# A new beginning for an attention kernel: bias columns, a power operation, two context buffers

**Trace summary.** One profiled execution on the slowest core, in us unless ns is written; L12 is line 12 of the kernel. 1 busy time (PEld: TensorE's weight loads), 2 busy tenths in 40 slices (PEclk: granted clock), 3 DMA queues, 4 the chain that ended last, 5 costly groups with the idle time before them and its releaser, 6 DMA issues.

```text
span 324.2 us, 11954 instructions
## 1 busy us (share of the span) xinstructions
PE 276.7 (85%) x4695; PEld 213.3 (66%) x4695; DVE 247.0 (76%) x708; ACT 196.5 (61%) x418; POOL 174.4 (54%) x354
## 2 busy tenths in 40 slices
PE   3546537487999999999999999999999998999994
PEld 2523223346686868686868686868686877888782
DVE  8556498677689898989898989898989777565111
ACT  1317432639296868686868686868686865343440
POOL 8336164637266666666666666666767563220211
PEclk9999987669699999999999999999999999999998
DMA  5713988949587978787969697969693949210111
GB/s 168 188 18 88 203 183 204 253 90 244 112 210 188 220 178 222 179 209 189 224 172 230 168 228 172 235 161 240 164 246 90 257 100 248 56 38 4 38 34 32
DMA packets 56431, 52.55 MB, mean 162 GB/s; under 512 B 6196, under 2 KB 43960, under 8 KB 56376
## 3 DMA queue, kind: packets, MB, share of 16 engines
q1 hardware_dynamic: 56376, 51.79, 66.4%
HBM read 9.05 MB, written 4.19 MB: 41 GB/s over the span
## 4 chain that ended last, share of the span: by engine, by line
PE 34%; DVE 31%; issue 14%; ACT 14%; POOL 3%; DMA 1%; POOLq 0%; DVEq 0%; ACTq 0%
PE O L821 8%; DVE bstat L566 8%; DVE nmax L700 6%; ACT XN L455 5%; ACT VB L487 4%; DVE kspread L693 4%; PE T L808 4%; PE bankA L932 4%; PE bankC L885 4%; PE bankC L909 3%; PE S L836 3%; DVE qk L681 3%; DVE meanvar L577 2%; ACT E L467 2%; PE bankA L917 2%
## 5 line engine op out<-in xcount | busy, mean ns | idle before, releaser
L700 DVE TENSOR_REDUCE nmax<-S 128x8 f32<-128x512 f32 x128 | 87.2, 686 | 20.8 <-PE S L836 19.7
L467 ACT ACTIVATE E<-T 128x512 f32<-128x512 f32 x128 | 75.8, 593 | 39.3 <-PE T L808 30.5
L821 PE MATMUL O<-VB,E 128*64 128x18 f32 x2048 | 81.5, 212 | 2.4 <-DVE ON L712 2.2
L821 PEld LDWEIGHTS O<-VB,E 128*64 128x64 f32 x2048 | 71.1, 138 | 18.2 <-issue 15.0
L808 PE MATMUL T<-QS,KS 100*128 100x64 bf16 x1024 | 51.6, 195 | 3.7 <-ACT E L467 3.7
L836 PE MATMUL S<-KS,QS 96*64 96x128 bf16 x1024 | 52.3, 228 | 2.5 <-DVE nmax L700 2.5
L393 POOL TENSOR_TENSOR qk_res<-qk,parts 128x512 f32<-128x512 f32 x32 | 37.1, 1159 | 29.4 <-ACT parts L475 29.4
L836 PEld LDWEIGHTS S<-KS,QS 96*64 96x64 bf16 x1024 | 34.7, 112 | 24.5 <-issue 18.1
L808 PEld LDWEIGHTS T<-QS,KS 100*128 100x128 bf16 x1024 | 39.1, 98 | 10.8 <-ACT E L467 5.2
L475 ACT ACTIVATE parts<-qk 128x512 bf16<-128x512 f32 x32 | 20.1, 627 | 42.0 <-DVE qk L681 42.0
L693 DVE COPY kspread<-parts 64x512 bf16<-64x512 bf16 x96 | 41.2, 429 | 5.7 <-POOL parts L401 2.2
(11 more groups left out here) (89 smaller groups left out, 363.4 us busy)
## 6 DMA issues: line engine op xcount, KB each, us to landing
KS<-kspread SPq DMA_DIRECT2D x96, 256.0 KB, 4.5
QS<-parts SPq DMA_DIRECT2D x96, 128.0 KB, 4.4
C<-in_ctx_dram SPq DMA_DIRECT2D x16, 256.0 KB, 3.7
X<-in_x_dram SPq DMA_DIRECT2D x16, 256.0 KB, 4.2
out_dram<-Y SPq DMA_DIRECT2D x16, 256.0 KB, 2.8
QS<-nmaxT SPq DMA_DIRECT2D x16, 32.0 KB
KS<-head_ones SPq DMA_DIRECT2D x16, 16.0 KB
wss<-in_L_xcond_Wss_q_dram SPq DMA_DIRECT2D x1, 128.0 KB
```

Source lines behind the costliest of these rows:

```text
L467: nc.scalar.activation(E[:, j % 2, :], T_ps[j % 2][:, :], ACT.Exp, scale=SCALE).then_inc(exp_done[j], 1)
L700: nc.vector.tensor_reduce(nmax[:, :, j, :].rearrange("p h n -> p n h"), S_ps[j % 2][:, :].rearrange("p (n h k) -> p n h k", n=NP, h=2), AX ...
L821: ins = nc.tensor.matmul(O_ps[half][64 * b:64 * b + 64, at:at + VC], E[:, j % 2, (2 * n + b) * L:(2 * n + b + 1) * L], VB[ring][:, 2 * n + ...
```

**Old kernel.**

| what | value |
|---|---|
| median time (326.36 to 327.14) | 326.39 us |
| time of the profiled execution | 325.96 us |
| its span in the profile | 324.2 us |
| TensorE matmul busy | 276.7 us (85%) |
| VectorE busy | 247.0 us (76%) |
| ScalarE busy | 196.5 us (61%) |
| GpSimd busy | 174.4 us (54%) |
| mean granted TensorE clock | 0.96 |

**Task.**

```python
def ada_ln(x, c, W_ss, b_ss):                 # eps 1e-5
    h = (x - mean(x)) / sqrt(var(x) + eps)
    scale, bias = split(silu(c) @ W_ss + b_ss, 2)
    return (1 + scale)[:, None, :] * h + bias[:, None, :]

# x, ctx: (128, 64, 128); cond: (128, 128); 16 heads of 8
xq, xkv = ada_ln(x, cond, Wss_q, bss_q), ada_ln(ctx, cond, Wss_kv, bss_kv)
q = (xq @ Wq + bq).reshape(B, 64, 16, 8)
k, v = split((xkv @ Wkv + bkv).reshape(B, 64, 2, 16, 8))
attn = softmax(einsum('bqhd,bkhd->bhqk', q, k) / sqrt(8.0))
y = x + einsum('bhqk,bkhd->bqhd', attn, v).reshape(B, 64, 128) @ Wp + bp
```

**Patch.**

- The bias vectors are loaded as columns (one element to a partition) and not turned by matmuls; `Wp` is loaded last of the weights.
- The inverse root is one power operation on GpSimd, in a chain of four operations; the guess on VectorE and the Newton rounds go.
- The ones in `VB` are written by GpSimd, and the row of ones in `KS` goes in one transfer per buffer, behind all loads, where it was four.
- In the filling steps the queries' transposes go through bank T0, `cT` has two buffers, the next group's context is transposed and scaled inside the step, and the lowest key spread of groups 0 and 1 moves into the next step.

```diff
-    NEWTON = 3
-    GUESS = 4
-    LINKS = 1 + 4 * NEWTON + 1
-    MAGIC = 0x5F3759DF
+    LINKS = 4
...
-        cT = sb("cT", [P, COLS])
+        cT = sb("cT", [P, 2, COLS])
...
-            sp.dma_start(row_bss[:, 0, :], bss_q.unsqueeze(0)).then_inc(ss_in, 16)
-            sp.dma_start(row_bss[:, 1, :], bss_kv.unsqueeze(0)).then_inc(ss_in, 16)
-            sp.dma_start(wp[:, :], Wp).then_inc(w_in, 16)
+            sp.dma_start(col_bss[:, 0:2], bss_q.rearrange("(a h) -> h a", a=2),
+                         allow_slow_non_contiguous=True).then_inc(bias_in, 16)
+            sp.dma_start(col_bss[:, 2:4], bss_kv.rearrange("(a h) -> h a", a=2),
+                         allow_slow_non_contiguous=True).then_inc(bias_in, 16)
             sp.dma_start(wq[:, :], Wq).then_inc(w_in, 16)
             sp.dma_start(wkv[:, :], Wkv).then_inc(w_in, 16)
-            sp.dma_start(row_bq[:, :], bq.unsqueeze(0)).then_inc(w_in, 16)
-            sp.dma_start(row_bkv[:, :], bkv.unsqueeze(0)).then_inc(w_in, 16)
-            for g in range(1, RING):
+            sp.dma_start(C[:, 1], c_g[1]).then_inc(c_first[1], 16)
+            sp.dma_start(X[:, 1], x_g[1]).then_inc(x_first[1], 16)
+            sp.dma_start(col_b[:, 0:1], bq.rearrange("(hp r o) -> r hp o", r=R, o=1),
+                         allow_slow_non_contiguous=True).then_inc(col_in, 16)
+            sp.dma_start(col_b[:, 1:2], bkv[0:H].rearrange("(hp r o) -> r hp o", r=R, o=1),
+                         allow_slow_non_contiguous=True).then_inc(col_in, 16)
+            sp.dma_start(col_b[:, 2:3], bkv[H:2 * H].unsqueeze(1),
+                         allow_slow_non_contiguous=True).then_inc(col_in, 16)
+            for g in range(2, RING):
                 sp.dma_start(C[:, g], c_g[g]).then_inc(c_first[g], 16)
                 sp.dma_start(X[:, g], x_g[g]).then_inc(x_first[g], 16)
+            sp.dma_start(wp[:, :], Wp).then_inc(wp_in, 16)
             sp.dma_start(bp_all[:, :], bp.partition_broadcast(P)).then_inc(bp_in, 16)
-            sp.wait_ge(ones_ready, 2)
+            sp.wait_ge(ones_ready, 1)
             for i in range(RING):
-                for r in range(4):
-                    sp.dma_start(KS[i][SROWS + r:SROWS + r + 1, :, :, :],
-                                 head_ones[64 * (r % 2):64 * (r % 2) + HP, :, :, :]).then_inc(kones_in, 16)
+                sp.dma_start(KS[i][SROWS:AROWS, :, :, :],
+                             head_ones[2 * HP:6 * HP, :, :, :]).then_inc(kones_in, 16)
...
+            nc.gpsimd.memset(eps_all[:, :], EPS).then_inc(const_ready, 1)
+            nc.gpsimd.memset(minus_half[:, :], -0.5).then_inc(const_ready, 1)
             nc.gpsimd.memset(minus_one[:, :], -1.0).then_inc(const_ready, 1)
-            nc.gpsimd.memset(three_halves[:, :], 1.5).then_inc(const_ready, 1)
             nc.gpsimd.memset(unit[:, :], 1.0).then_inc(const_ready, 1)
-            pool.wait_ge(const_ready, 3)
...
+            pool.wait_ge(const_ready, 4)
...
+            def root_links(g):
+                r = g % RING
+                pool.wait_ge(meanvar_ready, g + 1)
+                nc.gpsimd.tensor_tensor(var_eps[:, :], meanvar[:, r, :, 1], eps_all[:, :], ALU.add).then_inc(root[0], 1)
+                nc.gpsimd.tensor_tensor(minus_mean[:, :], meanvar[:, r, :, 0], minus_one[:, :],
+                                        ALU.mult).then_inc(root[1], 1)
+                pool.wait_ge(root[0], g + 1)
+                nc.gpsimd.tensor_tensor(rstd[:, r, :], var_eps[:, :], minus_half[:, :], ALU.pow).then_inc(root[2], 1)
+                pool.wait_ge(root[1], g + 1)
+                pool.wait_ge(root[2], g + 1)
+                nc.gpsimd.tensor_tensor(shift[:, r, :], minus_mean[:, :], rstd[:, r, :], ALU.mult).then_inc(root[3], 1)
             nc.gpsimd.memset(kspread[:, :, :, :, :].bitcast(fp32), 0.0).then_inc(kspread_zero, 1)
-            for v in VB:
+            def clear_values(i):
+                v = VB[i]
                 nc.gpsimd.memset(v[:, :, :, :], 0.0).then_inc(vb_zero, 1)
-            root_links(0, (1, 0), 0, LINKS)
-            root_links(1, (2, 1), 0, LINKS)
-            pool.wait_ge(bp_in, 16)
+                pool.wait_ge(vb_zero, i + 1)
+                nc.gpsimd.memset(v[0:64, :, :, DH:HC], 1.0).then_inc(vb_ready, 1)
+                pool.wait_ge(vb_ready, 2 * i + 1)
+                nc.gpsimd.memset(v[64:128, :, :, HC + DH:VC], 1.0).then_inc(vb_ready, 1)
+                pool.wait_ge(vb_ready, 2 * i + 2)
+            clear_values(0)
+            clear_values(1)
+            root_links(0)
+            clear_values(2)
+            root_links(1)
+            clear_values(3)
...
-                links(0, 2)
                 rest(1)
-                links(2, 4)
                 rest(0)
-                links(4, 6)
-                links(6, 8)
-                links(8, 10)
-                links(10, 12)
+                if norm and maxima:
+                    root_links(t + 3)
                 last_part(1)
-                links(12, LINKS)
                 last_part(0)
+                if t == -2:
+                    root_links(2)
...
-                    flat = nmax[:, :, :, :].rearrange("p h j n -> p (h j n)")
-                    nc.gpsimd.tensor_tensor(nmax_b[:, 0, :], flat, unit[:, :], ALU.mult).then_inc(nmax_hi, 1)
+                    each = nmax[:, :, :, :].rearrange("p h j n -> p h (j n)")
+                    ones = unit[:, :].rearrange("p (h c) -> p h c", h=2)
+                    nc.gpsimd.tensor_tensor(nmax_b[:, :, 0, :], each, ones, ALU.mult).then_inc(nmax_hi, 1)
                     pool.wait_ge(nmax_hi, t + 1)
-                    nc.gpsimd.tensor_tensor(nmax_b[:, 1, :], flat, nmax_b[:, 0, :],
+                    nc.gpsimd.tensor_tensor(nmax_b[:, :, 1, :], each, nmax_b[:, :, 0, :],
                                             ALU.subtract).then_inc(nmax_lo, 1)
...
+                if t < -1:
+                    normalised_c()
+                    normalised_x()
...
+                if t == -1:
+                    normalised_c()
...
+                if t == -1:
+                    normalised_x()
...
-            def guess_link(g, groups, i):
...
-            nc.vector.memset(ones_row[:, :], 1.0).then_inc(ones_ready, 1)
-            nc.vector.memset(head_ones[:, :, :, :].bitcast(fp32), 0.0).then_inc(cond_dve, 1)
...
+            for h2 in range(2):
+                nc.vector.memset(head_ones[32 * h2:32 * h2 + 32, :, h2, :], 1.0)
+                ins = nc.vector.memset(head_ones[32 * h2:32 * h2 + 32, :, 1 - h2, :], 0.0)
+            ins.then_inc(ones_ready, 1)
...
-            for i in range(GUESS):
-                guess_link(0, (1, 0), i)
+            dve.wait_ge(bias_in, 16 * 2)
+            nc.vector.tensor_scalar(col_bss[:, 0:4:2], col_bss[:, 0:4:2], 1.0, None, ALU.add).then_inc(bss_ready, 1)
+            dve.wait_ge(bss_ready, 1)
+            dve.wait_ge(ada_done, 1)
+            nc.vector.tensor_tensor(ada[:, :, :], C_ps[:, :].rearrange("p (a b) -> p a b", a=4),
+                                    col_bss[:, :].unsqueeze(2).to_broadcast([P, 4, B]),
+                                    ALU.add).then_inc(ada_ready, 1)
             dve.wait_ge(w_in, 16 * N_W)
-            for dst, src in ((wq_r, wq[:, :]), (wk_r, wkv[:, 0:H]), (row_bq_r, row_bq[:, :]),
-                             (row_bk_r, row_bkv[:, 0:H])):
+            for dst, src in ((wq_r, wq[:, :]), (wk_r, wkv[:, 0:H])):
                 ins = nc.vector.tensor_copy(dst[:, :].rearrange("i (r hp) -> i r hp", r=R),
                                             src.rearrange("i (hp r) -> i r hp", r=R))
             ins.then_inc(w_ready, 1)
-            dve.wait_ge(bias_done, 1)
-            nc.vector.tensor_copy(col_bias[:, :], A_ps[:, B:B + 7]).then_inc(bias_ready, 1)
...
+            def group_stats(g, inputs, n0):
                 for half in range(2):
-                    row_stats(g, g, C, c_in, NP, half)
-                for half in range(2):
...
+                    row_stats(g, g, inputs, None, n0, half)
+            group_stats(1, C, NP)
+            group_stats(1, X, 0)
+            await_row_stats(1)
+            mean_and_variance(1)
             dve.wait_ge(fb_done, 1)
+            dve.wait_ge(col_in, 16 * 3)
             nc.vector.tensor_tensor(fb[:, :, :], A_ps[:, 0:3 * B].rearrange("p (a b) -> p a b", a=3),
-                                    col_bias[:, 4:7].unsqueeze(2).to_broadcast([P, 3, B]),
+                                    col_b[:, :].unsqueeze(2).to_broadcast([P, 3, B]),
                                     ALU.add).then_inc(fb_ready, 1)
-            for i in range(GUESS):
-                guess_link(1, (2, 1), i)
             dve.wait_ge(fb_ready, 1)
             dve.wait_ge(ada_ready, 1)
+            group_stats(2, C, NP)
             dve.wait_ge(kspread_zero, 1)
-            dve.wait_ge(vb_zero, RING)
-            for v in VB:
...
-                def spread(part, ready):
...
+                def spread(part, ready, g):
```

(188 more changed lines are left out.)

26 lines of the change are left out of this document (7 added, 19 removed).

**Estimate beforehand.** Bound before the loop by a chain of short steps on several engines, then by a cycle through VectorE, TensorE and ScalarE. 326.4 - 14 (up to the third group's bias) - 4 (steady steps) = 308 us, range 301 to 316.

**Outcome.** New time over old: 0.9536, so faster.

The changed kernel took 311.1 us, the kernel before 326.98 us beside it: ratio 0.9536, 95% interval 0.9502 to 0.957. It is 16 us faster by these medians, and the forecast of 308 us with its range of 301 to 316 us held.

A forecast was written before the change was run, and what follows sets the result against it.

The forecast's parts named there:

- The beginning: Before the first scaled context: bias columns, a four-operation root and moved statistics bring that scaling from 20.35 to about 13 us, 7 us less.
- The steady steps: In 13 loop steps: the guess, about 0.6 us, leaves VectorE; 7 us at most, half counted, 4 us.
- The filling steps: From first scaled context to the third group's bias: 33.0 us become an estimated 24 us.
- the allowance for transfers: Up to the third group's bias: transfers fully busy from 30 to 40 us, so 14 us counted, not 16.
- The rival for the long second filling step: Second filling step, few-bytes run: engines at half clock set it; bias near 39.8 us, ratio 0.957 to 0.960; no chance given.
- The way to slower: GpSimd power operation and column loads: 0.7 us more in 13 steps, no gain ahead, about 335 us; slower 0.05.

**Why the prediction was right, and which term was too large.**

The main cause is the shorter start. With everything of the change in place the third group's query bias comes at 42.32 us instead of 53.36, and 11.0 of the 13.3 us that the profiled span lost are gone by then. By runs that had the parts one after another, they are: the root in the steady steps 3.6 us, the beginning ahead of the first scaled context 8.0 us, the filling steps 2.8 us, together 14.4 us (326.89 to 312.51 us in those runs). Forecast were 4, 7 and 7 us: the beginning gave a little more, and the filling much less.

- **The beginning, forecast 7 us: right.** The forecast was that without the seven bias matmuls, the long root chain and half of one group's statistics the first context would be scaled at about 13 us instead of 20.35. It was scaled at 12.76 us, and with the old filling steps put back on the new beginning the kernel kept it (12.87 us) and took 315.31 us, 8.0 us less than with the new root alone (323.29 us). Which of these pieces gave how much wasn't tried.
- **The steady steps, forecast 4 us: right.** The forecast was that taking the guess, 0.6 us a step, off VectorE would bring about half of it back, since TensorE was nearly full. With only the root of the loop replaced the step went from 16.05 to 15.76 us and the kernel from 326.89 to 323.29 us. The other half doesn't return: with the root moved off the chain of waits that it stood on, the step stayed at 15.79 us, with TensorE busy 95 of 100 us.
- **The filling steps: the mechanism was right, the size was not.** The forecast said that from the first scaled context to the third group's bias 33 us would become 24 by the engines alone; it then took 2 us off for transfers, so 7 us of gain were counted. It became 42.32 - 12.76 = 29.6 us, a gain of 3.4 us, and with the old filling steps put back the kernel took 2.8 us more. With an eighth of the bytes in the stacks of the first two groups the same stretch took 25.6 us. So of the 3.6 us that the forecast missed, 1.6 are in the engines' part (25.6 instead of 24) and 2.0 in the allowance for transfers, which cost 4.0 us. The cause is a wait: measured from one group's key bias to the next, the first filling step shrank from 12.95 to 7.75 us, and the second grew from 13.09 to 16.09 us, because its parts may only be overwritten when the stacks of the group before have landed. VectorE waited 4.0 us and ScalarE 5.5 us for that; with few bytes both waits vanished, and the kernel took 307.90 us, some 5 us less. The transfers' price varies from run to run: two more recordings of the same filling steps took 26.9 and 27.3 us, with VectorE waiting 2.4 and 3.2 us for the stack.
- **The rival for the long second filling step, TensorE's half clock from 30 to 40 us,** falls for the most part: the third key product took 2.08 us at that clock, but 2.05 us in the kernel before, whose clock was at 0.50 there too; the transposes ahead of it took 1.11 us instead of 0.60. With idle TensorE kept occupied the granted clock from 30 to 40 us rose from 0.50 to 0.83, and the kernel took 313.04 us as against 312.51. That run is no clean zero for the clock: the key product came down to 1.56 us, but 1.03 us of added work stood in front of it.
- **A slip of reading.** The forecast called 53.36 us the third key bias; it is the query bias, and the key's was at 51.27. The difference taken from it, 14 us, measured 11.0 like for like (key: 11.5).
- **The way to slower, a power operation of several microseconds and late columns: not met.** The power operation took 1.64 to 1.72 us, and the four operations of the first root 2.3 us (7.47 to 9.80) where the fourteen on GpSimd before took 4.0 (8.07 to 12.10). The late first steps didn't come, and the first bias columns were there when VectorE asked for them (it used them at 7.23 us, behind its own statistics).
- **Not tried alone:** the row of ones in four transfers instead of sixteen. The sixteen held the issuing queue for 10.99 us in the trace before (9.70 to 20.69). The four now start at 11.37 us and the first stack is issued at 19.13 us, so an estimate from these rows is that sixteen would have held it up by some 3 us.

The full transfers moved 217 GB/s from 30 to 40 us at a busy share of 1.09. The Trainium skill, page DMA: Bandwidth & Descriptors, section "Where 436 GB/s comes from", gives 435 GB/s as what binds a transfer within SBUF. The trace shows half of that with the transfers fully busy, and the measurement decides: a sum for such stacks is made with the measured rate.

**What to carry to other kernels.**

Where a filling phase is shortened, add up the bytes that its steps hand on and divide by the rate that the trace shows at full share (here six stacks of 256 KB and six of 128 KB a group, 2.3 MB, at 217 GB/s: 10.6 us): a first step that comes out shorter than that, as the 7.75 us did here, meets its own transfers in the second. Compare the clock of two kernels at the same piece of work and not at the same time of the trace. Small operations taken off the chain of a steady step may bring less than their sum: here 0.29 us of about 0.55, where the fullest engine had 0.64 us of idle time a step. A chain of waits in a step where one engine is busy 95% may name one of several equal paths; move its member away before believing that it sets the step.

**What the runs showed of the hardware.**

On GpSimd a power operation on 128x8 elements took 1.65 us on average over 16 of them, where a multiplication of that shape took 0.20 us; one power still beat twelve Newton operations of 0.20 to 0.23 us on average, which took 3.4 us with their gaps. With the transfers busy 0.88 of the time, a key stack of 256 KB took 5.8 to 9.5 us from issue to landing (14 to 40 us of the trace after), where the median over the kernel before was 4.5 us. The two matmuls of a key product (128x512 f32) took 2.05 and 2.08 us at a granted clock of 0.50 and 1.13 us with the clock at 0.98.
